# A vision block on one core: the expert choice in eight pieces, t centred earlier, the bias beside the second spread

## The chip, the core and the metric

The program runs on one core of a Trainium2 chip. The time is that of the device for one execution, in microseconds (us). The engines are PE (TensorE, with its weight loads PEld), DVE (VectorE), ACT (ScalarE), POOL (GpSimd) and SP (SyncE, whose queue issues the DMAs).

## What is computed

The input x has 2 images of 64 channels and 256 x 256 points. Four stages are added to it one after the other: a gated product of two projections, a mixture of 8 experts (2 chosen per point), a deformable convolution, and a pooled mixture of 32 experts. The change lies in the code that does the last part of the first stage and the whole second one:

```python
# stage 1, its end: t was summed over rows before, per channel
out = g * (_ln(t, ln_out_w, ln_out_b) @ W_i + b_i)      # g = sigmoid(ln(x) @ W_g + b_g)
x = x + out                                             # called x1 below
# stage 2, with n = _ln_t(x1) per point
router_probs = jax.nn.softmax(n @ router_w + router_b, axis=-1)
top_p, top_i = jax.lax.top_k(router_probs, 2)
top_p = top_p / jnp.sum(top_p, axis=-1, keepdims=True)
expert_out = jnp.einsum('bnd,edc->bnec', n, expert_w) + expert_b
x = x1 + sum over the two chosen of top_p * expert_out  # called x2 below
```

The next stage wants x2 divided by the root of its variance over the channels, which this code makes too (xr), with its sums over the points.

## The kernel before

All phases are written out by hand for each engine; semaphores order them. The phase of this change, `phase_gate_experts`, handles the points in 128 steps of 1024 (two rows of 512 points, their 64 channels in the two halves of the 128 partitions). It is a pipeline of slots. In slot j each engine does, in one fixed order, a part of several steps: step j is loaded and its t is centred, step j - 4 (`D_GATE`) goes through gate and projection, j - 5 (`D_TURN`) becomes x1, j - 12 (`D_ROWS`) has the rows of its chosen weights turned, j - 13 (`D_FETCH`) has rows and x1 fetched again, j - 14 (`D_EXPERT`) goes through the experts, j - 15 (`D_CENTRE2`) is centred as x2, j - 21 (`D_SCALE`) becomes xr. 150 slots in all: 36 unrolled, 7 turns of a loop over 12, and 30 unrolled. The order within a slot, before the change:

- PE: turn gz back (S0), g and z (banks S1, S2), `spread(t, 0)`, x2 centre (S0), `experts(t, 0)` (expert pairs 0 and 1), `spread(t, 1)`, t centre (S0), x1 centre with the router's logits (S1 and S2), the turned roots and rows (S0), `experts(t, 1)` (pair 2, bias, pair 3).
- DVE: x2 add, x1 add, in every fourth slot (phase 0, `t.j % 4 == 0`) the reciprocal of the roots and a copy, gate and z scaled, `weigh(t, 0)` (four products), in phases 0 and 1 half of the choice, the reduction of x2's squares, `weigh(t, 1)`, a copy of the logits, the reductions for t and x1, in phase 2 the end of the choice.
- ACT: squares for the variances, the sigmoid, in phase 2 the shares, copies of turned rows, the sum of xr, in phase 3 the roots.
- POOL: xr, then the bias of gate and z, then gz.
- SP: rows out, x and t in, x1 twice in (xd), x2 out, xr out, rows in four times (rows4), the roots of x2 spread (r2s).

A spread makes the weights of the chosen experts stand beside each channel: four matmuls, each with 32 rows of the array (a strip), into the banks Q to Q + 3. Weighing multiplies them with x1; the experts' matmuls add up in bank Y. The choice handles four slots' points (32 columns of 128 points) at once, in 16 numbered steps, each of which waits for the step before:

```python
def experts(t, part):
    for pair in (2 * part, 2 * part + 1):
        pe.wait_ge(weighed, ...)
        if pair == 3:
            nc.tensor.matmul(bank[:, Y, :], ebias[:, :], rows4[0:32, (t.j - D_EXPERT) % 2, :], ...)
        for half in range(2): ...
```

Of the kernel before, what the change touches and what calls it, by code (L numbers as in the profile page):

```python
# [8 lines left out]
ALU = mybir.AluOpType  # L9
# [379 lines left out]
def phase_gate_experts(nc, io, scratch, rstd, xsum):  # L389
# [3 lines left out]
    D_GATE, D_TURN, D_ROWS, D_FETCH, D_EXPERT, D_SCALE = 4, 5, 12, 13, 14, 21  # L393
    D_CENTRE2 = D_EXPERT + 1
    SLOTS_ALL = STEPS + D_SCALE + 1
    NW = 2 * C + EXPERTS + EXPERTS * C
    KT, K1, K2 = 0, 1, 2
    with Scope(nc, "ge") as s:
# [52 lines left out]
                  (rank[:, :], io["rank"]), (ebias[:, :], io["expert_b"]), (sel[:, :, :].rearrange("p a n -> p (a n)"), io["expert_sel"])]  # L451
# [69 lines left out]
        def _(sp):  # L521
# [7 lines left out]
            def slot(t):  # L529
                if scaling_group(t) and phase_of(t) == 1:  # L530
                    wait(sp, rrow_ready, groups_before(t, 3))
                    sp.dma_start(scratch["rrow"][t.j // 4 % 3], rrow[:, :]).then_inc(rrow_out, 16)
# [41 lines left out]
                if t.has(D_SCALE - 1):  # L574
                    u = (t.j - D_SCALE + 1) % 2
                    made = t.j - 5
                    wait(sp, rrow_out, 16 * (made // 4 - D_CENTRE2 // 4 + 1) + 16 * (CYCLE // 4) * t.turn)
# [13 lines left out]
        def _(pool):  # L591
# [16 lines left out]
            def slot(t):  # L608
                if t.has(D_SCALE):
                    r, u = t.j - D_SCALE, (t.j - D_SCALE) % 3  # L610
                    pool.wait_ge(r2_in[r % 2], t.count(D_SCALE, 0, 2, 32))
                    wait(pool, xr_out[u], t.count(D_SCALE, 3, 3, 32))
                    wait(pool, summed, t.count(D_SCALE, 3))
                    pool.tensor_tensor(xr[:, u, :], x2T[:, r % CYCLE, :], r2s[:, r % 2, :], ALU.mult).then_inc(xr_ready, 1)
                if t.has(D_GATE):
# [7 lines left out]
                    pool.tensor_tensor(gz[:, :, :], gate[:, :, :], z[:, :, :], ALU.mult).then_inc(gz_ready, 1)  # L623

# [3 lines left out]
        def _(pe):  # L628
# [38 lines left out]
            def slot(t):  # L667
                if t.has(D_TURN):
# [3 lines left out]
                    else:  # L672
                        pe.wait_ge(t_squared, t.count(1))
                    if t.j % 4 == 1 and t.j > 16:
# [1756 lines left out]
```

## Time and profile before

| what | before |
|---|---|
| median of 3 runs | 11734.1 us (11586.83 to 11761.79) |
| profiled execution | 11586.93 us, its span 11584.8 us |
| busy share of the span: PE, PEld, DVE, ACT, POOL | 82%, 50%, 61%, 50%, 25% |
| granted clock of TensorE, mean over the span | 0.855 |
| this phase in the span | from 1533 us (first load of x) to 3564 us (last store of xr) |

The rows below are of the one profiled execution, and times in them are microseconds from the start of its span. L653 are the spreads, L660 the bias, L663 the expert pairs, L644 all centrings and projections, L677 the turning of gz; L836 weighing, L877 the x2 add, L884 the x1 add, L827 the reductions, L901 the scalings, L847 to L868 the choice; L614 xr, L623 gz; L537 and L573 rows out and in, L532 the roots out, L542 x in; L487 is the helper that waits. The page's slices of 290 us are too coarse for a phase of 2030 us, so windows of it are used: its head (1650 to 1957), its loop (1957 to 3203), its tail (3203 to 3400) and its drain.

### The profile page before, as it was taken

How to read it: one execution, taken by the hardware profiler on the slowest of the kernel's cores; microseconds unless marked ns; L12 is line 12 of the kernel's file. 1: busy time of each engine (PE TensorE's matmuls, PEld its weight loads, DVE VectorE, ACT ScalarE, POOL GpSimd, SP SyncE). 2: the span in 40 equal slices, each digit the busy share in tenths (PEclk: the TensorE clock that was granted, in tenths of full speed). 3: DMA queues.
4: the chain of work that ended last, by engine and by line, in shares of the span. 5: the costliest groups of instructions: out<-in, count | busy, mean ns of one | idle time of the engine just before them, and what ended most of it. 6: DMA issues, size and time to landing. Idle time of an engine off the chain costs nothing. (4 is left out here: it accounts for less than half of the span.)

```text
span 11584.8 us, 226418 instructions
## 1 busy us (share of the span) xinstructions
PE 9525.0 (82%) x74361; PEld 5804.5 (50%) x74362; DVE 7109.6 (61%) x9766; ACT 5827.9 (50%) x7868; POOL 2905.9 (25%) x1766
## 2 busy tenths in 40 slices
PE   9888879888984999999999759999999999536537
PEld 6777754444441555555555425555555555335426
DVE  0777758888872777777777636666666666341242
ACT  2222222222222777777777737777777777331221
POOL 0000023333321333333333313333333333100000
PEclk8555589999995999999999968888889999668769
DMA  4222235555555222222222252222222222313515
GB/s 118 81 77 77 83 99 149 146 145 147 146 134 137 76 76 76 77 73 78 78 77 73 67 122 72 71 71 71 71 72 75 71 71 72 76 35 95 165 44 162
DMA packets 1467717, 1072.65 MB, mean 93 GB/s; under 512 B 963334, under 2 KB 1159286, under 8 KB 1466250
## 3 DMA queue, kind: packets, MB, share of 16 engines
q1 hardware_dynamic: 1446412, 1026.73, 33.0%
q10 hardware_dynamic: 20480, 33.57, 0.9%
q8 instruction: 682, 11.17, 0.4%
q14 instruction: 143, 1.17, 0.0%
HBM read 765.02 MB, written 227.73 MB: 86 GB/s over the span
## 5 line engine op out<-in xcount | busy, mean ns | idle before, releaser
L1573 DVE SCALAR_TENSOR_TENSOR sa_prod<-sa_group,sa_hat_y 120x1536 f32<-120x1536 f32 x1024 | 1795.8, 1754 | 1600.1 <-PE sa_group L1294 1595.9
L1497 POOL TENSOR_TENSOR sa_moved<-sa_moved,sa_hat_y 120x1536 f32<-120x1536 f32 x512 | 1767.0, 3451 | 2868.3 <-ACT sa_moved L1385 2868.3
L1294 PE MATMUL sa_group<-sa_hat_x,sm_sel 32*120 32x512 f32 x9216 | 1851.8, 677 | 195.0 <-issue 181.7
L1332 PEld LDWEIGHTS sa_result<-sa_prod,sa_table 120*64 120x64 f32 x24576 | 1334.5, 137 | 587.5 <-issue 391.7
L1332 PE MATMUL sa_result<-sa_prod,sa_table 120*64 120x128 f32 x24576 | 1554.7, 276 | 0.0
L1385 ACT ACTIVATE sa_moved<-sa_group 120x1536 f32<-120x1536 f32 x512 | 743.3, 1452 | 713.9 <-PE sa_group L1294 713.9
L1438 ACT ACTIVATE sa_far<-sa_xy,sa_node_x 96x512 f32<-96x512 f32 x1548 | 1022.4, 708 | 0.0
L1287 PE MATMUL sa_group<-sm_z,sm_om_w 97*96 97x512 f32 x1548 | 860.6, 700 | 117.0 <-DMA sm_om_w<-low_om_scratch 77.4
L1562 DVE SCALAR_TENSOR_TENSOR sa_hat_x<-sa_far,sa_slope 96x1024 f32<-96x1024 f32 x772 | 934.6, 1211 | 0.1
L750 ACT ACTIVATE ge_sq<-ge_bank 128x512 f32<-128x512 f32 x384 | 229.1, 597 | 1368.0 <-PE ge_bank L644 1084.2
L282 PE MATMUL pr_ppr<-pr_wc,pr_xs 64*128 64x128 f32 x4096 | 780.9, 434 | 149.5 <-DVE pr_pre L337 144.8
L1443 ACT ACTIVATE sa_slope<-sa_far,sa_slow_end 96x1024 f32<-96x1024 f32 x774 | 889.8, 1150 | 25.2
L1294 PEld LDWEIGHTS sa_group<-sa_hat_x,sm_sel 32*120 32x120 f32 x9216 | 475.5, 186 | 731.6 <-issue 715.1
L1332 PEld LDWEIGHTS sa_result<-sa_moved,sa_table 120*64 120x64 f32 x12288 | 714.2, 143 | 222.1 <-issue 222.1
L282 PEld LDWEIGHTS pr_ppr<-pr_wc,pr_xs 64*128 64x128 f32 x4096 | 708.5, 322 | 222.0 <-DVE pr_pre L337 215.9
L1332 PE MATMUL sa_result<-sa_moved,sa_table 120*64 120x128 f32 x12288 | 816.3, 285 | 0.0
L663 PE MATMUL ge_bank<-ge_prod,ge_wst 128*64 128x512 f32 x2048 | 576.8, 643 | 175.8 <-DVE ge_prod L836 164.7
L836 DVE TENSOR_TENSOR ge_prod<-ge_bank,ge_xd 128x512 f32<-128x512 f32 x1024 | 635.0, 682 | 130.0 <-PE ge_bank L653 129.5
L310 ACT ACTIVATE pr_gate<-pr_pre 128x256 f32<-128x256 f32 x512 | 213.4, 417 | 785.0 <-DVE pr_pre L337 785.0
L1287 PEld LDWEIGHTS sa_group<-sm_z,sm_om_w 97*96 97x96 f32 x1548 | 266.7, 184 | 675.8 <-issue 596.7
L337 DVE SCALAR_TENSOR_TENSOR pr_pre<-pr_ppr,norm_rstd,pr_bias 128x128 f32<-128x128 f32 x2048 | 552.8, 343 | 83.2 <-DVE pr_ab L348 69.4
L1505 POOL TENSOR_SCALAR sa_hat_x<-sa_hat_x,sa_flat_tip 96x512 f32<-96x512 f32 x516 | 356.4, 691 | 944.6 <-DVE sa_hat_x L1562 944.6
(330 smaller groups left out, 13243.7 us busy)
## 6 DMA issues: line engine op xcount, KB each, us to landing
sa_table<-table_scratch SPq DMA_DIRECT2D x774, 360.0 KB
pr_xs<-in_x SPq DMA_DIRECT2D x512, 128.0 KB, 2.6
ge_xd<-ge_x1T SPq DMA_DIRECT2D x512, 128.0 KB, 2.4
table_scratch<-su_wide SPq DMA_DIRECT2D x72, 648.0 KB
sm_z<-xr_scratch SPq DMA_DIRECT2D x262, 128.0 KB
sa_xa<-xr_scratch SPq DMA_DIRECT2D x258, 128.0 KB, 3.1
sa_xa<-x_scratch SPq DMA_DIRECT2D x258, 128.0 KB, 3.1
st_xs<-in_x SPq DMA_DIRECT2D x256, 128.0 KB, 2.6
```

Source lines behind the costliest of these rows:

```text
L282: last = nc.tensor.matmul(ppr[:, 2 * (u % 2) + half, g].rearrange("t q n -> t (q n)"), xs[half * C:half * C + C, u, g * P:g * P + P], wc[h ...
L663: last = nc.tensor.matmul(bank[halves[half], Y, :], wst[:, pair, :], prod[:, 2 * pair + half, :], start=(pair == 0), stop=(pair == 3), ski ...
L836: nc.vector.tensor_tensor(prod[:, n, :], bank[:, Q + n % 4, :], xd[:, u, n % 2, :], ALU.mult).then_inc(weighed, 1)
L1287: last = nc.tensor.matmul(group[0:ROWS3, g, kind, :], om_w[0:ZROWS, u, ROWS3 * kind:ROWS3 * kind + ROWS3], z[0:ZROWS, u, :], start=True, s ...
L1294: last = nc.tensor.matmul(group[0:KROWS, g, third, :], sel[strip, :], src(strip), start=True, stop=True)
L1332: last = nc.tensor.matmul(result[C * half:C * half + C, u, 0, P * (k % 2):P * (k % 2) + P], table[:, u, third, 2 * k + j, :], tokens[:, k] ...
L1385: nc.scalar.activation(moved[:, k], group[0:KROWS, g], ACT.Copy).then_inc(moved_ready, 1)
L1438: nc.scalar.activation(far[:, j, :], xy[:, 0, :], ACT.Abs, bias=node_x[0:ROWS3, j:j + 1], scale=2.0).then_inc(far_ready, 1)
L1443: nc.scalar.activation(slope[:, 2 * part:2 * part + 2], far[:, 2 * part:2 * part + 2], ACT.Relu, bias=slow_end[0:ROWS3], scale=-0.5).then_ ...
L1497: pool.tensor_tensor(moved[:, k], moved[:, k], hat_y[:, u], ALU.mult).then_inc(prod_pool, 1)
L1562: nc.vector.scalar_tensor_tensor(out=hat_x[:, u, 2 * part:2 * part + 2].rearrange("p j n -> p (j n)"), in0=far[:, 2 * part:2 * part + 2].r ...
L1573: nc.vector.scalar_tensor_tensor(out=prod[:, k].rearrange("p t n -> p (t n)"), in0=group[0:KROWS, g].rearrange("p t n -> p (t n)"), scalar ...
```

## The change

Experts, rows, fetch and scaling move one slot later, and the pipeline has two slots more (`SLOTS_ALL`). The choice is cut into eight pieces, two in each of four slots: one between the weighings, behind the reductions for x2 and t, and one at the end of the slot; shares come in phase 3. t is centred right behind x2, into bank S2 instead of S0, ahead of the experts' first pairs. The bias is issued ahead of the second spread's strips, which come in the order 1, 2, 3, 0. ACT does the sigmoid first and both squares behind it. POOL makes xr behind gz, and SP stores it one slot later. The bounds of several waits are adapted.

```diff
@@ -390,9 +390,10 @@

     STEPS = B * H // 4
     CYCLE, BEGIN, CYCLES = 12, 36, 7
-    D_GATE, D_TURN, D_ROWS, D_FETCH, D_EXPERT, D_SCALE = 4, 5, 12, 13, 14, 21
+    D_GATE, D_TURN, D_ROWS, D_FETCH, D_EXPERT, D_SCALE = 4, 5, 13, 14, 15, 22
     D_CENTRE2 = D_EXPERT + 1
-    SLOTS_ALL = STEPS + D_SCALE + 1
+    SCALED = D_CENTRE2 // 4
+    SLOTS_ALL = STEPS + D_SCALE + 2
...
@@ -559,11 +561,11 @@
                     for half in range(2):
                         sp.dma_start(at_step(scratch["x2"], t.step(D_CENTRE2), half),
                                      x2T[halves[half], (t.j - D_CENTRE2) % CYCLE, :]).then_inc(x2_out[u], 16)
-                if t.has(D_SCALE):
-                    u = (t.j - D_SCALE) % 3
-                    sp.wait_ge(xr_ready, t.count(D_SCALE))
+                if t.has(D_SCALE + 1):
+                    u = (t.j - D_SCALE - 1) % 3
+                    sp.wait_ge(xr_ready, t.count(D_SCALE + 1))
                     for half in range(2):
-                        sp.dma_start(at_step(scratch["xr"], t.step(D_SCALE), half), xr[halves[half], u, :]).then_inc(xr_out[u], 16)
+                        sp.dma_start(at_step(scratch["xr"], t.step(D_SCALE + 1), half), xr[halves[half], u, :]).then_inc(xr_out[u], 16)
...
@@ -606,12 +608,6 @@
             over = lambda at: bias[:, None, at:at + C].to_broadcast([P, BLK, C])

             def slot(t):
-                if t.has(D_SCALE):
...
-                    pool.tensor_tensor(xr[:, u, :], x2T[:, r % CYCLE, :], r2s[:, r % 2, :], ALU.mult).then_inc(xr_ready, 1)
...
@@ -621,6 +617,12 @@
                     pool.wait_ge(gated, t.count(D_GATE))
                     wait(pool, gz_turned, t.count(D_GATE, 1))
                     pool.tensor_tensor(gz[:, :, :], gate[:, :, :], z[:, :, :], ALU.mult).then_inc(gz_ready, 1)
+                if t.has(D_SCALE):
...
+                    pool.tensor_tensor(xr[:, u, :], x2T[:, r % CYCLE, :], r2s[:, r % 2, :], ALU.mult).then_inc(xr_ready, 1)
...
@@ -648,7 +650,9 @@

             def spread(t, part):
                 u = (t.j - D_EXPERT) % 2
-                for strip in range(4):
+                if part == 1:
+                    nc.tensor.matmul(bank[:, Y, :], ebias[:, :], rows4[0:32, u, :], start=False, stop=False, skip_group_check=True)
+                for strip in (1, 2, 3, 0):
                     rows_at = slice(32 * strip, 32 * strip + 32)
                     last = nc.tensor.matmul(bank[:, Q + strip, :], sel[rows_at, part, :], rows4[rows_at, u, :], start=True, stop=True)
                 last.then_inc(spread_mm, 1)
@@ -656,9 +660,6 @@
             def experts(t, part):
                 for pair in (2 * part, 2 * part + 1):
                     pe.wait_ge(weighed, t.count(D_EXPERT, 1, 1, 8, 2 * pair + 2) if t.j > D_EXPERT else 2 * pair + 2)
-                    if pair == 3:
-                        nc.tensor.matmul(bank[:, Y, :], ebias[:, :], rows4[0:32, (t.j - D_EXPERT) % 2, :], start=False, stop=False,
-                                         skip_group_check=True)
                     for half in range(2):
                         last = nc.tensor.matmul(bank[halves[half], Y, :], wst[:, pair, :], prod[:, 2 * pair + half, :],
...
@@ -693,24 +696,24 @@
                     else:
                         pe.wait_ge(x2_squared, t.count(D_CENTRE2, 1))
...
                     blocks(whole(S0), x2T[:, (t.j - D_CENTRE2) % CYCLE, :], centre[:, :]).then_inc(x2_centred, 1)
+                if t.has(0):
+                    pe.wait_ge(ts_in[t.j % 6], t.count(0, 0, 6, 32))
+                    if t.has(D_GATE):
+                        pe.wait_ge(z_ready, t.count(D_GATE))
+                    else:
+                        wait(pe, t_squared, t.count(0, 1))
+                    blocks(whole(S2), ts[:, t.j % 6, :], centre[:, :]).then_inc(t_centred, 1)
                 if t.has(D_EXPERT):
                     wait(pe, x2_ready, t.count(D_EXPERT, 1))
                     experts(t, 0)
                     pe.wait_ge(weighed, t.count(D_EXPERT, 1, 1, 8, 4) if t.j > D_EXPERT else 4)
                     spread(t, 1)
-                if t.has(0):
-                    pe.wait_ge(ts_in[t.j % 6], t.count(0, 0, 6, 32))
-                    if t.has(D_CENTRE2):
-                        pe.wait_ge(x2_squared, t.count(D_CENTRE2))
-                    elif t.has(D_TURN):
-                        pe.wait_ge(x1_ready, t.count(D_TURN))
-                    else:
-                        wait(pe, t_squared, t.count(0, 1))
-                    blocks(whole(S0), ts[:, t.j % 6, :], centre[:, :]).then_inc(t_centred, 1)
                 if t.has(D_TURN):
                     pe.wait_ge(x1_ready, t.count(D_TURN))
+                    if t.has(0):
+                        pe.wait_ge(t_squared, t.count(0))
                     if t.has(D_GATE):
                         pe.wait_ge(g_ready, t.count(D_GATE))
                         pe.wait_ge(z_ready, t.count(D_GATE))
...
@@ -752,18 +755,18 @@
             whole = lambda at: bank[:, at, :].rearrange("p (a k c) -> p a k c", a=1, c=C)

             def slot(t):
-                if t.has(D_CENTRE2):
-                    square(t, D_CENTRE2, K2, whole(S0), x2_centred, x2_reduced, x2_squared)
                 if t.has(D_GATE):
                     act.wait_ge(g_biased, t.count(D_GATE))
                     nc.scalar.activation(gate[:, :, :], gate[:, :, :], ACT.Sigmoid).then_inc(gated, 1)
-                if choosing(t) and phase_of(t) == 2:
+                if t.has(D_CENTRE2):
+                    square(t, D_CENTRE2, K2, whole(S0), x2_centred, x2_reduced, x2_squared)
+                if t.has(0):
+                    square(t, 0, KT, whole(S2), t_centred, t_reduced, t_squared)
+                if choosing(t) and phase_of(t) == 3:
                     act.wait_ge(odds_ready, groups_before(t, 1))
                     for n in range(2):
                         last = nc.scalar.activation(share[:, n, :], odds[:, :], ACT.Sigmoid, scale=1.0 - 2 * n)
                     last.then_inc(shared, 1)
-                if t.has(0):
-                    square(t, 0, KT, whole(S0), t_centred, t_reduced, t_squared)
                 if t.has(D_TURN):
...
                 for n in range(4 * part, 4 * part + 4):
                     nc.vector.tensor_tensor(prod[:, n, :], bank[:, Q + n % 4, :], xd[:, u, n % 2, :], ALU.mult).then_inc(weighed, 1)

-            def choose(t):
+            def choose(t, part):
                 g = groups_before(t, 2)
...
-                def largest(number, src, most, hot):
-                    step(number, nc.vector.tensor_reduce(most[:, :], src[:, :, :], AX.X, ALU.max))
-                    step(number + 1, nc.vector.tensor_tensor(eq[:, :, :], src[:, :, :], wide(most), ALU.is_equal))
-                    step(number + 2, nc.vector.tensor_tensor(eq[:, :, :], eq[:, :, :], over(rank), ALU.mult))
-                    step(number + 3, nc.vector.tensor_reduce(k1[:, :], eq[:, :, :], AX.X, ALU.max))
-                    step(number + 4, nc.vector.tensor_tensor(hot[:, :, :], over(rank), wide(k1), ALU.is_equal))
-
-                if phase_of(t) == 0:
+                def most(number, src, out):
+                    step(number, nc.vector.tensor_reduce(out[:, :], src[:, :, :], AX.X, ALU.max))
+
+                def hottest(number, src, out):
+                    step(number, nc.vector.tensor_tensor(eq[:, :, :], src[:, :, :], wide(out), ALU.is_equal))
+
+                def ranked(number):
+                    step(number, nc.vector.tensor_tensor(eq[:, :, :], eq[:, :, :], over(rank), ALU.mult))
+
+                def first(number):
+                    step(number, nc.vector.tensor_reduce(k1[:, :], eq[:, :, :], AX.X, ALU.max))
+
+                def hot(number, out):
+                    step(number, nc.vector.tensor_tensor(out[:, :, :], over(rank), wide(k1), ALU.is_equal))
+
+                at = (phase_of(t), part)
+                if at == (0, 0):
                     step(1, nc.vector.tensor_tensor(ln[:, :, :], lg[:, :, :], wide(rinv[:, K1, :]), ALU.mult))
                     step(2, nc.vector.tensor_tensor(ln[:, :, :], ln[:, :, :], over(bias[:, 2 * C:]), ALU.add))
-                    largest(3, ln, m1, h1)
-                if phase_of(t) == 1:
+                    most(3, ln, m1)
+                if at == (0, 1):
+                    hottest(4, ln, m1)
+                    ranked(5)
+                if at == (1, 0):
+                    first(6)
+                    hot(7, h1)
                     step(8, nc.vector.scalar_tensor_tensor(out=level(l2), in0=level(h1), scalar=-1e30, in1=level(ln), op0=ALU.mult, op1=ALU.add))
-                    largest(9, l2, m2, h2)
-                if phase_of(t) == 2:
+                if at == (1, 1):
+                    most(9, l2, m2)
+                    hottest(10, l2, m2)
+                if at == (2, 0):
+                    ranked(11)
+                    first(12)
+                    hot(13, h2)
+                if at == (2, 1):
+                    nc.vector.tensor_tensor(odds[:, :], m1[:, :], m2[:, :], ALU.subtract).then_inc(odds_ready, 1)
+                if at == (3, 0):
                     dve.wait_ge(shared, g + 1)
                     step(14, nc.vector.tensor_tensor(h1[:, :, :], h1[:, :, :], wide(share[:, 0, :]), ALU.mult))
                     step(15, nc.vector.tensor_tensor(h2[:, :, :], h2[:, :, :], wide(share[:, 1, :]), ALU.mult))
-                    rows_made = t.j - D_ROWS
-                    if rows_made >= 0:
+                if at == (3, 1):
+                    if t.j >= D_ROWS:
                         dve.wait_ge(w_turned, t.count(D_ROWS) if t.has(D_ROWS) else STEPS)
                     step(16, nc.vector.tensor_tensor(wcat[:, :, 1, :], h1[:, :, :], h2[:, :, :], ALU.add))
                     nc.vector.tensor_tensor(wcat[:, :, 0, :], wcat[:, :, 1, :], wide(rinv[:, K1, :]), ALU.mult).then_inc(w_chosen, 1)
...
@@ -902,12 +929,12 @@
                                                 r.to_broadcast([P, BLK, C]), ALU.mult).then_inc(done, 1)
                 if t.has(D_EXPERT):
                     weigh(t, 0)
-                if choosing(t) and phase_of(t) < 2:
-                    choose(t)
-                if choosing(t) and phase_of(t) == 2:
-                    nc.vector.tensor_tensor(odds[:, :], m1[:, :], m2[:, :], ALU.subtract).then_inc(odds_ready, 1)
                 if t.has(D_CENTRE2):
                     reduce(t, D_CENTRE2, K2, x2_squared, x2_reduced)
+                if t.has(0):
+                    reduce(t, 0, KT, t_squared, t_reduced)
+                if choosing(t):
+                    choose(t, 0)
                 if t.has(D_EXPERT):
                     weigh(t, 1)
                 if t.has(D_TURN):
@@ -915,13 +942,10 @@
                     dve.wait_ge(x1_centred, t.count(D_TURN))
                     src = bank[:, S1:S1 + 2, 0:4 * (C + EXPERTS)].rearrange("p a (k n) -> p a k n", k=4)
                     nc.vector.tensor_copy(lg[:, at:at + BLK, :].rearrange("p (a k) e -> p a k e", a=2), src[:, :, :, C:]).then_inc(lg_ready, 1)
-                if t.has(0):
-                    reduce(t, 0, KT, t_squared, t_reduced)
-                if t.has(D_TURN):
                     reduce(t, D_TURN, K1, x1_squared, x1_reduced)
-                if choosing(t) and phase_of(t) == 2:
-                    choose(t)
-                if t.has(D_SCALE + 1) and phase_of(t) == 1:
+                if choosing(t):
+                    choose(t, 1)
+                if t.has(D_SCALE + 1) and (t.j - D_SCALE - 1) % 4 == 3:
                     first = t.j - D_SCALE - 4
                     dve.wait_ge(summed, t.count(D_SCALE, 1))
```

## Rows read from the trace of the kernel before

**Rows 1.** L884 alone in head and loop; length, busy DVE (count), clock, DMA share, GB/s.

```profile
1650.00:1957.00 307.00, 14.33 (x21) 0.97 0.52 139
1957.00:3203.00 1246.00, 56.69 (x83) 0.97 0.55 146
```

**Rows 2.** Waits of PE in the loop: us in total, times, longest.

```profile
PE ge_bank L663 <- DVE ge_prod L836: 102.5, 125, 2.7
```

**Rows 3.** PE in time, two slots; start, length, idle before in brackets.

```profile
2002.62 0.65 PE L677 MATMUL ge_bank<-ge_ident,ge_gz 128*128 128x128 f32 x4
...
2007.63 2.27 PE L663 MATMUL ge_bank<-ge_prod,ge_wst 128*64 128x512 f32 x8 [0.41 <-DVE ge_prod L836]
2009.83 1.14 PE L653 MATMUL ge_bank<-ge_rows,ge_sel 32*128 32x512 f32 x8
2010.90 1.16 PE L644 MATMUL ge_bank<-ge_centre,ge_ts 128*128 128x128 f32 x8
...
2014.09 1.12 PE L660 MATMUL ge_bank<-ge_rows,ge_ebias 32*128 32x512 f32 x2
...
2016.15 0.66 PE L677 MATMUL ge_bank<-ge_ident,ge_gz 128*128 128x128 f32 x4
...
2022.14 2.27 PE L663 MATMUL ge_bank<-ge_prod,ge_wst 128*64 128x512 f32 x8 [1.39 <-DVE ge_prod L836]
...
2029.37 1.08 PE L663 MATMUL ge_bank<-ge_prod,ge_wst 128*64 128x512 f32 x4 [1.59 <-DVE ge_prod L836]
```

**Rows 4.** DVE in time, the same two slots.

```profile
2006.28 2.48 DVE L836 TENSOR_TENSOR ge_prod<-ge_bank,ge_xd 128x512 f32<-128x512 f32 x4 [0.50 <-PE ge_bank L653]
...
2011.04 2.48 DVE L836 TENSOR_TENSOR ge_prod<-ge_bank,ge_xd 128x512 f32<-128x512 f32 x4 [1.68 <-PE ge_bank L653]
...
2016.42 0.69 DVE L877 TENSOR_TENSOR ge_x2T<-ge_bank,ge_x1T 128x512 f32<-128x512 f32 x1 [1.42 <-PE ge_bank L663]
...
2017.63 0.74 DVE L889 RECIPROCAL ge_rinv<-ge_sd 128x96 f32<-128x96 f32 x1
2018.52 1.05 DVE L892 COPY ge_rs<-norm_rstd 128x32 f32 x1
...
2023.64 1.38 DVE L855 TENSOR_TENSOR ge_ln<-ge_ln,ge_bias 128x256 f32<-128x256 f32 x1
...
2025.51 0.43 DVE L848 TENSOR_TENSOR ge_eq<-ge_ln,ge_m 128x256 f32<-128x256 f32 x1
```

**Rows 5.** SP in time: from one load of xs to the next.

```profile
2285.49 1.23 SPq L542 DMA_DIRECT2D ge_xs<-in_x  x2
...
2299.18 0.54 SPq L542 DMA_DIRECT2D ge_xs<-in_x  x1
```

**Rows 6.** Waits of SP in the loop, then the head, then the tail.

```profile
SPq L487 <- ACT ge_rows L775: 21.1, 13, 3.6
SPq L532 <- ACT ge_rrow L780: 14.6, 14, 2.4
...
SPq L537 <- ACT ge_rows L775: 40.8, 15, 6.1
...
SPq L537 <- ACT ge_rows L775: 31.5, 9, 7.9
```

**Rows 7.** POOL by line in the loop: busy, mean ns, idle before with releasers.

```profile
L614 POOL TENSOR_TENSOR ge_xr<-ge_x2T,ge_r2s 128x512 f32<-128x512 f32 x83 | 105.7, 1273 | 683.0 <-DMA ge_r2s<-rrow_scratch 676.4 <-ACT ge_junk L787 6.7
```

**Rows 8.** POOL in time: a slot of the loop, and the drain.

```profile
2023.46 1.28 POOL L623 TENSOR_TENSOR ge_gz<-ge_gate,ge_z 128x512 f32<-128x512 f32 x1 [0.59 <-POOL ge_z L619]
...
3530.03 1.26 POOL L614 TENSOR_TENSOR ge_xr<-ge_x2T,ge_r2s 128x512 f32<-128x512 f32 x1 [9.77 <-DMA ge_r2s<-rrow_scratch]
...
3561.32 1.26 POOL L614 TENSOR_TENSOR ge_xr<-ge_x2T,ge_r2s 128x512 f32<-128x512 f32 x1 [5.11 <-DMA ge_r2s<-rrow_scratch]
```

**Rows 9.** PE in time, filling: two slots without experts begin.

```profile
1624.13 1.09 PE L677 MATMUL ge_bank<-ge_ident,ge_gz 128*128 128x128 f32 x4 [4.14 <-ACT ge_rows L775]
...
1634.26 1.09 PE L677 MATMUL ge_bank<-ge_ident,ge_gz 128*128 128x128 f32 x4 [3.68 <-ACT ge_rows L775]
```

More of the change, by code:

```diff
@@ L530, in slot @@
                 if scaling_group(t) and phase_of(t) == 1:
-                    wait(sp, rrow_ready, groups_before(t, 3))
+                    wait(sp, rrow_ready, groups_before(t, SCALED))
                     sp.dma_start(scratch["rrow"][t.j // 4 % 3], rrow[:, :]).then_inc(rrow_out, 16)
@@ L576, in slot @@
                     made = t.j - 5
-                    wait(sp, rrow_out, 16 * (made // 4 - D_CENTRE2 // 4 + 1) + 16 * (CYCLE // 4) * t.turn)
+                    wait(sp, rrow_out, 16 * (made // 4 - SCALED + 1) + 16 * (CYCLE // 4) * t.turn)
                     wait(sp, xr_ready, t.count(D_SCALE - 1, 2))
@@ L623, in slot @@
                     pool.tensor_tensor(gz[:, :, :], gate[:, :, :], z[:, :, :], ALU.mult).then_inc(gz_ready, 1)
+                if t.has(D_SCALE):
+                    r, u = t.j - D_SCALE, (t.j - D_SCALE) % 3
+                    pool.wait_ge(r2_in[r % 2], t.count(D_SCALE, 0, 2, 32))
+                    wait(pool, xr_out[u], t.count(D_SCALE, 3, 3, 32))
+                    wait(pool, summed, t.count(D_SCALE, 3))
+                    pool.tensor_tensor(xr[:, u, :], x2T[:, r % CYCLE, :], r2s[:, r % 2, :], ALU.mult).then_inc(xr_ready, 1)
             run(pool, slot)
@@ L672, in slot @@
                     else:
-                        pe.wait_ge(t_squared, t.count(1))
-                    if t.j % 4 == 1 and t.j > 16:
-                        pe.wait_ge(rrow_ready, groups_before(t, 3))
+                        wait(pe, x1_ready, t.count(D_TURN, 1))
+                    if t.j % 4 == 1 and t.j > 4 * SCALED + 4:
+                        pe.wait_ge(rrow_ready, groups_before(t, SCALED))
                     for q in range(4):
@@ L683, in slot @@
                     blocks(whole(S1), xs[:, (t.j - D_GATE) % 4, :], both(wg)).then_inc(g_mm, 1)
+                    if t.j <= D_TURN:
+                        pe.wait_ge(t_squared, t.count(0, 1))
                     blocks(whole(S2), ts[:, (t.j - D_GATE) % 6, :], both(wi)).then_inc(z_mm, 1)
@@ L723, in slot @@
                 if t.has(D_ROWS) or scaling_group(t) and phase_of(t) == 0:
-                    if t.has(0):
-                        pe.wait_ge(t_squared, t.count(0))
+                    if t.j >= D_CENTRE2:
+                        pe.wait_ge(x2_squared, t.count(D_CENTRE2) if t.has(D_CENTRE2) else STEPS)
                     else:
-                        pe.wait_ge(x2_squared, t.count(D_CENTRE2) if t.has(D_CENTRE2) else STEPS)
+                        pe.wait_ge(x1_ready, t.count(D_TURN))
                 if phase_of(t) == 0 and scaling_group(t):
@@ L776, in slot @@
                 if phase_of(t) == 0 and scaling_group(t):
-                    act.wait_ge(r_turned, groups_before(t, 3))
-                    if t.j // 4 > 4:
-                        act.wait_ge(rrow_out, 16 * groups_before(t, 4))
+                    act.wait_ge(r_turned, groups_before(t, SCALED))
+                    if t.j // 4 > SCALED + 1:
+                        act.wait_ge(rrow_out, 16 * groups_before(t, SCALED + 1))
                     nc.scalar.activation(rrow[:, :], bank[0:32, S0, P:2 * P], ACT.Copy).then_inc(rrow_ready, 1)
@@ L884, in slot @@
                     nc.vector.tensor_tensor(x1T[:, r % CYCLE, :], bank[:, S0, :], xs[:, r % 4, :], ALU.add).then_inc(x1_ready, 1)
-                if phase_of(t) == 0 and 4 <= t.j <= STEPS + D_CENTRE2 + 4:
+                if phase_of(t) == 0 and 4 <= t.j <= STEPS + D_CENTRE2:
                     dve.wait_ge(rooted, groups_before(t))
-                    if t.j // 4 > 4:
-                        dve.wait_ge(r_turned, groups_before(t, 4))
+                    if t.j >= 12:
+                        dve.wait_ge(w_chosen, groups_before(t, 2) if t.j // 4 <= 35 else 33)
+                    if t.j // 4 > SCALED + 1:
+                        dve.wait_ge(r_turned, groups_before(t, SCALED + 1))
                     nc.vector.reciprocal(rinv[:, :, :].rearrange("p a k -> p (a k)"), sd[:, :, :].rearrange("p a k -> p (a k)")).then_inc(inverted, 1)
```

12 lines of the change are left out of this document (4 added, 8 removed).

## The prediction

> **What bounds the kernel now.** I read the stage table first. The change touches one phase, the gated product and the first experts, which takes 2030 of 11584.8 us; the other phases keep their instructions. Its slots up to 35 are unrolled (the head), 84 run in a loop, and some 13 full ones are unrolled behind it (the tail); then it drains. [rows 1] counts one x1 add (L884) a slot: 307 / 21 = 14.6 us a slot in the head, 1246 / 83 = 15.0 in the loop. The granted clock is 0.97 in both (1 is the level of 2.4 GHz), so the clock isn't the story.
>
> Next the waits. In the loop PE waits above all for one thing, the weighed products that DVE hands to the expert matmuls: 102.5 us in 125 waits [rows 2], 1.2 us a slot. The timeline of PE shows where. A slot without choice runs from one turning of gz to the next, 2002.62 to 2016.15: 13.53 us with one wait of 0.41 [rows 3], so PE's own work is 13.1 us. In the slot of phase 0 that follows, PE waits 1.39 and 1.59 us [rows 3]: DVE has a reciprocal, a copy and then the first half of the choice ahead of each weighing [rows 4]. So PE and DVE alone would say that up to 1.2 us a slot, some 150 us, can be had.
>
> The third view changes that. The queue that issues the DMAs (SP) has 19 or 20 to issue in every slot. In a loop slot where it waits for nothing it takes from 2285.49 to 2299.18, 13.69 us [rows 5], the issues and the address arithmetic between them. Over the loop its two large waits, both for ScalarE's turned rows and roots, make 21.1 + 14.6 = 36 us of 1246 [rows 6]. **In the loop SP is fuller than PE**: 1210 / 83 = 14.6 us a slot without these waits, the pause where the loop turns included. In the unrolled head and tail, where addresses are constants, its wait for the rows alone is 40.8 and 31.5 us [rows 6], in fewer slots: there it has room.
>
> **The change part by part.**
>
> The choice in eight pieces. The sixteen steps on DVE, 0.42 us each where nothing disturbs them [rows 4], are neither fewer nor more. Before, seven stand between the two weighings in phase 0 and six in phase 1; now three (two in phase 3), and the other piece stands behind the last reduction. Between the weighings DVE now has two reductions (0.7 each) and 1.0 to 1.4 us of choice. In a slot without choice the second weighing began 4.76 us after the first (2006.28 to 2011.04, [rows 4]), of which 2.48 is the first itself, and now it begins later, by the two PE steps below: 2.3 + 1.0 + 1.05 = 4.3 us are open for 2.4 to 2.8 us of work. Cover: PE's run of t centre, two expert pairs and the spread. The second piece, at most 0.9 us, precedes the x2 add of the next slot, which waited 1.42 us for PE in the same slot [rows 4]. But the reduction of x1, which stands before it, now waits alone for ScalarE (the reduction of t used to fill that gap), and ends when it did. I charge 0.15 us a slot.
>
> t centred ahead of the experts. The same eight matmuls, 1.16 us with about 0.15 under their neighbours [rows 3], move from behind the second spread into the place where PE waits 0.41 to 1.39 us for the first weighing. They need z scaled, which DVE does ahead of that weighing. So the wait at the first pair goes, and the second spread starts 0.6 us later in a slot without choice, earlier in phase 0.
>
> The bias. It is 1.12 us long [rows 3], some 1.05 from start to next start, on PE alone, between the last two pairs. In its new place it and strips 1 to 3 use different rows of the array, but strip 0 reads the same 32 rows and must follow. Four strips together take 1.07 us (2009.83 to 2010.90, [rows 3]), so the spread with the bias takes two rounds, 2.1 us, as much as bias and spread took apart. PE saves nothing; bounds are 0 and 1.05 us a slot, and I take 0 because of the shared rows. The second weighing starts 1.05 us later and the last pair no longer stands behind the bias, which cancels.
>
> POOL's product for xr behind gz. It waited 676 us in the loop for its DMA at the head of POOL's queue, ahead of the gate [rows 7], and moves to where the data is there. It now follows gz at once. A step of the choice that meets a POOL product takes 1.38 us and not 0.43 (L855 at 2023.64 beside L848 two steps on, [rows 4]; gz ran from 2023.46, [rows 8]), so about one step a slot loses 0.95 us in the piece between the weighings: 2.4 to 2.8 becomes 3.3 to 3.7 of the 4.3 open. The Trainium skill, on the page SBUF — State Buffer, section Who interferes with whom, has it that a VectorE instruction with two SBUF inputs and a GpSimd one that reads SBUF exclude each other for the whole instruction; the trace agrees. By that rule with no cover, one block a slot, the price would be 0.95 x 128 = 122 us, an estimate, and the sum below 75 - 122, so 47 us slower; that is the road of the slower rival. I take 0 for the cover above.
>
> SP. Its DMAs stay as many and in the same order; the store of xr belongs to the step before, so SP no longer waits for this slot's POOL. Nothing is taken from its 14.6 us. Behind SP stand the rows that the first spread needs, so where PE gets faster than SP the wait reappears on PE ahead of that spread.
>
> One slot more. A fill slot without experts takes 10.1 us (1624.13 to 1634.26, [rows 9]): +10. In the drain six xr start from 3530.03 to 3561.32, 6.26 us apart [rows 8], because store and next load wait for the same product; with the store a slot later two are in flight: about 3.1 each, -18.
>
> Sum. A slot of phases 1 to 3 becomes 13.1 + 0.15, about 13.3. In phase 0 the reciprocal and copy (2017.63 to 2019.57 [rows 4]) delay the first weighing by about 1.3: 14.7. Mean 13.7. Head 21 x 0.9 = 19; tail, taken like the head, 13 x 0.9 = 12; in the loop PE would reach 13.7 too but SP can't: there I take SP's two waits, 36. **36 + 19 + 12 + 18 - 10 = 75 us.** The profiled execution took 11586.9 (span 11584.8), so 11512 against it. It is the fastest of what is shown; the median is 11734.1, 147 above it. Against that, which a new median is likeliest to resemble, the forecast is 11734 - 75 = 11659.
>
> **The rivals.** *SP shrinks with PE*: part of its issue time may be pressure that eases when the slots are even. For: a slot without waits is 13.69 us [rows 5] and the mean 14.6, so SP too has bad slots. Against: the 13.69 is no less than PE's 13.7. Then the loop goes to about 13.9 with its turns: 84 x 1.1 = 92 instead of 36, in all about 130 us, 11604; with a bias that does overlap 150, 11584.
>
> *Slower*: DVE becomes the bound through POOL. DVE's round without waits, estimated from its timeline, of which [rows 4] are a part, is two weighings 4.8, four scalings and adds 2.4, three reductions 2.1, the gap before the third 0.75, the choice 2.1, its share of the reciprocal 0.4, copies and signals 0.7: 13.3. Each step caught by gz or xr adds 0.95. Up to 1.7 us a slot, nearly two steps, the slot stays under 15.0; with two it is 15.2 everywhere, 0.2 x 128 = 26, with 10 of fill and the 18 of the drain 18 us slower, 11752; a third caught step makes it 140 us. For: gz and xr now touch and cover 2.5 us. Against: the open time of 4.3 us takes one block whole, and a block needs POOL's 1.3 us to fall on a step.
>
> *It does nothing*: the bias saves nothing, the loop stays with SP at 15.0, head and tail gain what fill costs: 0 to 25 us, 11720.
>
> **How the numbers follow.** Forecast 0.5, SP shrinks 0.22, slower 0.13, nothing 0.15. All four lie between -1.3 and +0.3 per cent. What moves the measured time more is the spread of 175 us between runs of the same kernel. The range takes the gain of 130 against the fast end (11587 - 130 = 11457) and the slower rival against the median: 11450 to 11770. A measurement of this kernel tells about 2 per cent from no change, 235 us; no case reaches it without that spread: faster 0.03, same 0.94, slower 0.03.
>
> **What would show it.** Right: in the loop PE's waits for the products fall from 102 us to under 30, and SP's two waits from 36 to near 0, with new waits of PE for the rows' DMA ahead of the first spread; slots of the head at 13.7; bias plus second spread 2.1 us from start to next start; xr in the drain some 3 us apart. Wrong: the loop well under 14.4 us a slot, or DVE's steps of choice at 1.3 us twice a slot and the second weighing waiting for DVE and not for PE.

## Result, and the profile after

| | before | changed |
|---|---|---|
| median of 4 runs | 11729.3 | 11142.7 us |
| runs | 11586.8, 11724.4, 11734.1, 11761.8 | 11138.9, 11141.1, 11144.4, 11322.8 us |
| profiled execution (span) | 11586.9 (11584.8) | 11141.1 (11139.2) us |
| gated phase | 2032.3 | 1942.0 us |
| sampling, image 0 / image 1 | 2889.6 / 3053.7 | 2883.0 / 2706.0 us |

The ratio is 0.9537, 95% interval 0.9429 to 0.9645: faster, and far below the forecast's range. (The first phase, which no kernel here touches, took 272 us in seven of the profiled executions, 353 in two and 448 in five for a reason that stays open, and the runs of most kernels, the medians too, lie about as far apart, so what follows compares phases.) The gated phase is `phase_gate_experts`, the one that was changed; the sampling is the deformable convolution behind it, one pass for each image. Between the two profiled executions, both with a short one, 446 us went: 90 in the changed phase, 348 in the second image's sampling and 7 in the first's, whose code the diff doesn't touch.

The sampling first: the stretches of its two passes in the kernel before, with busy times of PE, its weight loads, DVE, ACT and POOL, then granted clock, DMA share and GB/s, and the same of the changed kernel.

```profile
3713.60:6603.20 2889.60, 2681.17 (x25874) 1481.11 (x25874) 2060.46 (x1607) 2263.04 (x2579) 1062.23 (x525) 0.96 0.29 76
6850.90:9904.60 3053.70, 2836.53 (x25874) 1538.65 (x25874) 2060.87 (x1607) 2263.83 (x2579) 1062.01 (x525) 0.90 0.27 72
```

```profile
3621.60:6504.60 2883.00, 2684.47 (x25874) 1483.25 (x25874) 2060.32 (x1607) 2262.66 (x2579) 1061.47 (x525) 0.96 0.29 76
6752.30:9458.30 2706.00, 2587.84 (x25874) 1453.57 (x25874) 2060.12 (x1607) 2262.39 (x2579) 1061.87 (x525) 1.00 0.30 79
```

The same instructions, the same work of DVE, ACT and POOL; only PE's busy time and its clock differ. Next, the queue that fetches instructions, in the page's list of queues (packets, MB, share): before, then changed.

```profile
q8 instruction: 682, 11.17, 0.4%
```

```profile
q8 instruction: 403, 6.60, 0.3%
```

By the times of these packets, 286 fell in each pass before (a pass is 32 turns of PE's loop over jobs: 7 in the first and 9 in each of the 31 others, give or take one), 286 and **7** after. Each packet is 11.17 MB / 682 = 16.4 KB, a block of 256 instructions of 64 bytes as compiled. Then what PE waited for in the second pass, before and changed; "issue" is time in which it waited for nothing that the profile shows.

```profile
PE sa_group L1294 <- issue: 83.9, 31, 3.0
...
PE sa_group L1287 <- issue: 39.6, 31, 2.2
```

```profile
PE sa_group L1318 <- ACT sa_mask L1420: 103.0, 128, 0.9
PE sa_group L1311 <- DMA sm_om_w<-low_om_scratch: 39.1, 1, 39.1
```

Before, every one of 31 turns back to the loop's start costs PE 2.7 + 1.3 us in which it waits for no engine; after, "issue" is gone from the list. The trace shows where the time goes: the branch that closes the loop (L1343) lasts 3.3 to 3.8 us at these 31 turns, and 0.08 at the last, which isn't taken; in the changed kernel's second pass (L1367) it lasts 0.21 to 0.25. One such turn of the kernel before, at 8010.4, in time and in stretches of 10 us:

```profile
8014.30 2.07 PE L1294 MATMUL sa_group<-sa_hat_x,sm_sel 32*120 32x512 f32 x6 [2.79 <-issue]
8017.34 5.28 PE L1287 MATMUL sa_group<-sm_z,sm_om_w 97*96 97x512 f32 x6 [0.97 <-issue]
```

```profile
8000.00:8010.00 10.00, 10.00 (x130) 6.71 (x128) 9.43 (x7) 9.21 (x11) 4.16 (x2) 1.00 0.32 93
8010.00:8020.00 10.00, 6.24 (x38) 2.92 (x35) 2.29 (x3) 3.17 (x4) 2.66 (x2) 0.68 0.28 56
8020.00:8030.00 10.00, 10.00 (x30) 2.60 (x30) 3.77 (x4) 5.95 (x6) 1.45 (x1) 0.50 0.39 116
8030.00:8040.00 10.00, 10.00 (x96) 6.18 (x92) 7.02 (x5) 5.44 (x7) 3.47 (x1) 0.79 0.01 2
8040.00:8050.00 10.00, 9.21 (x96) 5.44 (x93) 5.87 (x6) 7.68 (x10) 4.31 (x3) 1.00 0.15 27
```

PE stands 3.8 of 10 us, and the granted clock goes to 0.50, the level of 1.2 GHz, and is at 1.00 again in the stretch from 8040 (0.68 and 0.79 are means of stretches in which it changed). The six L1287 matmuls take 5.28 us; in the changed kernel's second pass they take 2.82 (L1311 at 7532.93). So the pass lost 83.9 + 39.6 = 123.5 us standing and 2836.5 - 2587.8 = 249 by slower matmuls; 24 us less of waiting for ACT (79 for 103) come off, and 348 is left. In the first pass before it is 98 us standing and 93 by slower matmuls, and the pass is 184 longer than 2706.

Now the gated phase. Its x1 add (L884 before, L909 now) in head, loop and tail, to hold against [rows 1]:

```profile
1649.10:1929.70 280.60, 14.29 (x21) 0.99 0.56 149
1929.70:3169.90 1240.20, 57.18 (x84) 0.97 0.56 148
3169.90:3329.20 159.30, 8.16 (x12) 1.00 0.60 157
```

That is 13.4, 14.8 and 13.3 us a slot. PE's waits in the loop (against [rows 2]), then SP's (against [rows 6]):

```profile
PE ge_bank L657 <- DMA ge_rows<-rows_scratch: 80.1, 55, 3.3
PE ge_bank L678 <- issue: 19.6, 6, 3.7
PE ge_bank L664 <- DVE ge_prod L839: 8.5, 19, 0.6
```

```profile
SPq L575 <- PE ge_bank L664: 5.7, 19, 0.5
SPq L556 <- DVE ge_prod L839: 3.8, 10, 0.5
SPq L534 <- ACT ge_rrow L783: 0.7, 1, 0.7
```

PE hardly waits for products any more but for the rows that SP sends, and SP for almost nothing. Bias with second spread (against [rows 3]), and POOL's xr in the drain (against [rows 8]):

```profile
1843.11 0.69 PE L654 MATMUL ge_bank<-ge_rows,ge_ebias 32*128 32x512 f32 x1
...
1845.02 1.25 PE L646 MATMUL ge_bank<-ge_wcr,ge_x1T 128*128 128x144 f32 x8
```

```profile
3455.52 1.26 POOL L625 TENSOR_TENSOR ge_xr<-ge_x2T,ge_r2s 128x512 f32<-128x512 f32 x1 [9.54 <-DMA ge_r2s<-rrow_scratch]
...
3471.45 1.26 POOL L625 TENSOR_TENSOR ge_xr<-ge_x2T,ge_r2s 128x512 f32<-128x512 f32 x1 [1.36 <-DMA ge_r2s<-rrow_scratch]
```

### The profile page after: what moved, and what is told of

Read it like the earlier page. It is cut to its first block and busy times, and to the rows that moved or that the text cites. A ratio compares the mean times of both kernels' runs of the same rounds, so it can differ in the third digit from the quotient of the medians.

```text
span 11139.2 us, 226466 instructions
## 1 busy us (share of the span) xinstructions
PE 9225.2 (83%) x74360; PEld 5744.1 (52%) x74361; DVE 7022.1 (63%) x9766; ACT 5822.8 (52%) x7867; POOL 2899.5 (26%) x1766
## 5 line engine op out<-in xcount | busy, mean ns | idle before, releaser
L1318 PE MATMUL sa_group<-sa_hat_x,sm_sel 32*120 32x512 f32 x9216 | 1760.8, 646 | 102.1 <-issue 88.7
L1311 PE MATMUL sa_group<-sm_z,sm_om_w 97*96 97x512 f32 x1548 | 782.4, 645 | 77.5 <-DMA sm_om_w<-low_om_scratch 77.5
L1356 PEld LDWEIGHTS sa_result<-sa_moved,sa_table 120*64 120x64 f32 x12288 | 683.3, 138 | 201.9 <-issue 201.9
L1356 PE MATMUL sa_result<-sa_moved,sa_table 120*64 120x128 f32 x12288 | 781.3, 277 | 0.0
L664 PE MATMUL ge_bank<-ge_prod,ge_wst 128*64 128x512 f32 x2048 | 533.6, 615 | 59.3 <-DVE ge_prod L839 35.2
L1311 PEld LDWEIGHTS sa_group<-sm_z,sm_om_w 97*96 97x96 f32 x1548 | 245.4, 172 | 583.3 <-issue 504.1
```

Of the source, the lines that this page charges most:

```text
L1311: last = nc.tensor.matmul(group[0:ROWS3, g, kind, :], om_w[0:ZROWS, u, ROWS3 * kind:ROWS3 * kind + ROWS3], z[0:ZROWS, u, :], start=True, s ...
L1318: last = nc.tensor.matmul(group[0:KROWS, g, third, :], sel[strip, :], src(strip), start=True, stop=True)
L1356: last = nc.tensor.matmul(result[C * half:C * half + C, u, 0, P * (k % 2):P * (k % 2) + P], table[:, u, third, 2 * k + j, :], tokens[:, k] ...
```

## Experiments: where the sampling's time comes from

My theory: PE's loop over jobs, 1700 instructions, stays in PE's instruction memory or is fetched anew each turn by where it begins against the blocks of 256. The change moved everything behind it by 34 instructions. (A start below is the place of the loop's first instruction in PE's program.) The rivals: a state of the chip, or something that the changed phase leaves behind. The first four kernels add nothing but instructions that don't wait (two waits make one instruction):

```diff
             run(pe, slot)
+            for _ in range(120):
+                pe.wait_ge(loads, LOADED)
```

This is b_pad60; the others have 318 and 400 waits there, and the last 250, with 314 more ahead of the second image's setup.

**b_pad60.** 

> The kernel before with 60 instructions more on PE, each a wait on a semaphore that has long been passed, behind the last matmul of the gated phase; nothing else differs. Theory (place of the code): PE's loop over the jobs of the sampling, 1700 instructions, is fetched anew in every turn or stays in PE's instruction memory, by where it begins against the blocks of 256 instructions; from the times at which blocks were fetched in the straight code I reckon that 60 more put the second image's loop where it stays and the first image's where it doesn't. Then the second pass takes 2706 us and not 3054, with some 7 blocks fetched in it and not 286; the first stays between 2880 and 3055 with 286; the gated phase stays at 2032; the kernel takes 11240 to 11410 against 11587 to 11762. Rival 1 (a state of the chip or of the clock that the run falls into, or something that the changed phase leaves behind): nothing changes, 11587 to 11762, 286 blocks in each pass. Rival 2 (waits cost what they take): 60 x 0.05 = 3 us slower.

**b_pad159.** 

> The same kernel before with 159 such instructions in the same place. Theory (place of the code): now the first image's loop is the one that stays (some 7 blocks, 2706 us) and the second image's doesn't (286 blocks, 2880 to 3055); the gated phase stays at 2032; the kernel takes 11230 to 11410. Rival 1 (state of the chip, or what the changed phase leaves): 11587 to 11762. A third idea, that the second pass alone can be fast (something that the first pass warms up), would show no pass, or only the second, at 2706.

**a_pad200.** 

> The changed kernel with 200 such instructions behind the gated phase on PE: both loops of the sampling are where I reckon that they are fetched anew in each turn. Theory (place of the code): 286 blocks in both passes, each 2880 to 3055 us; the gated phase keeps its 1942 us; the kernel takes 11320 to 11670, so that against the kernel before little more than the gated phase's 90 us is left. Rival 1 (the change itself made the second pass fast): 11139 plus 10 us, second pass 2706.

**a_pad125_157.** 

> The changed kernel with 125 such instructions behind the gated phase and 157 more ahead of the second image's setup, so that I reckon both loops of the sampling to stay in PE's instruction memory. Theory (place of the code): 7 blocks or so in each pass, both 2706 us, the kernel 11139 - 177 = 10962, with up to 14 us for the waits themselves, and no spread of 140 to 180 us from run to run any more. Rival 1: 11139 to 11323 as the changed kernel.

Measured, with the loop's start modulo 256 as counted in the compiled program with its branch labels, and each pass's blocks and time (the compiled program has one instruction more behind the gated phase than asked for):

| kernel | start, image 0 | blocks, us | start, image 1 | blocks, us |
|---|---|---|---|---|
| before | 165 | 286, 2889.6 | 65 | 286, 3053.7 |
| changed | 199 | 286, 2883.0 | 99 | 7, 2706.0 |
| b_pad60 | 226 | 286, 2863.6 | 126 | 6, 2705.5 |
| b_pad159 | 69 | 6, 2709.3 | 225 | 286, 2890.5 |
| a_pad200 | 144 | 7, 2704.4 | 44 | 286, 2863.2 |
| a_pad125_157 | 69 | 7, 2704.4 | 126 | 7, 2705.6 |

60 idle instructions took 348 us out of the second pass of the kernel before; 159 moved the gain to the first pass, and a_pad200 took it out of the changed kernel's second pass. In all six the loop's branch lasts 3.3 to 4.2 us a turn in passes with 286 blocks and 0.21 to 0.25 in the others. That rules out the rivals. The ratios to the kernel before are 0.9748 (0.9555 to 0.9942), 0.9715 (0.9682 to 0.9747), 0.9639 (0.9563 to 0.9716) and 0.9575 (0.9278 to 0.9873): as whole programs all four are unclear, so the phases and the blocks carry the argument. I missed a_pad200: I had reckoned both its loops to be fetched anew, but had left the branch labels out of the count; how far luck helped the other three, which came out on the same short count, can't be told. With the labels the starts that stay (69 to 144) lie on one arc, between 65 and 165, which don't; a loop of 1700 touches seven blocks, not eight, from 7 x 256 - 1700 + 1 = 93 of 256 starts, and such an arc fits between these. Where on the circle it lies (it would begin at 66 to 69) is read off these runs and not derived, and so is it open why a fetched pass costs 157 us more from one start and 348 from another. And I had put the spread between runs on the sampling; in a_pad125_157 it is still there (10988 to 11156).

**a_fold**, the theory without any reckoning of places:

```diff
+            number, pairs = (lambda Y, X: 2 * Y + X), (lambda Y, X: Y)
+            after = lambda Y, X: (Y + (X + 1) // 2, (X + 1) % 2)
...
-            with pe.Fori(0, JOBS_Y) as Y:
-                for X in range(JOBS_X):
+            with pe.Fori(0, JOBS // 2) as Y:
+                for X in range(2):
```

> The changed kernel with PE's loop over the jobs of the sampling written for two jobs a turn and not four: the same matmuls in the same order, 64 turns of 850 instructions and not 32 of 1700. Theory (place of the code): a loop of 850 fits into PE's instruction memory wherever it begins, so both passes take 2706 us, plus at most 32 x 0.3 = 10 us for the turns, with a handful of blocks fetched; the kernel 11141 - 177 = 10964 to 10984. Rival (place is only a stand-in for something else in the padded kernels): one pass stays at 2865 to 3055, the kernel at 11120 to 11160.

Measured 10961.2 us in the profiled execution (ratio 0.9411, 0.9285 to 0.9537, unclear). Its stretches of the gated phase and of the two passes:

```profile
1532.70:3474.40 1941.70, 1702.92 (x10158) 953.48 (x10158) 1518.61 (x2754) 528.34 (x1171) 644.34 (x514) 0.96 0.54 144
3622.30:6327.40 2705.10, 2587.61 (x25874) 1453.54 (x25874) 2060.35 (x1607) 2262.78 (x2579) 1062.45 (x525) 1.00 0.30 79
6574.60:9279.90 2705.30, 2587.59 (x25874) 1453.52 (x25874) 2060.38 (x1607) 2262.78 (x2579) 1062.66 (x525) 1.00 0.30 79
```

Both passes at the clock of 1.00, from starts (199 and 19) of which the first had been a bad one for 1700 instructions; the branch lasts 0.21 to 0.23 us at each of the 63 turns. The kernels below are all built on this one.

## Experiments: what bounds the gated phase

**f_xd** takes the copies of x1 off SP:

```diff
                     square(t, 0, KT, whole(S2), t_centred, t_reduced, t_squared)
+                if t.has(D_FETCH):
...
+                    for half in range(2):
+                        for copy in range(2):
+                            act.dma_start(xd[halves[copy], u, half, :], x1T[...]).then_inc(xd_in[u], 16)
```

> The kernel with the loop of two jobs a turn, and in the gated phase the four copies of x1 per slot (xd, 4 of SP's 19 issues) go out from ScalarE's queue, in the place where ScalarE waits 5.9 us a slot for DVE. PE's program is the same. Theory of the prediction (in the gated loop SP is the bound): SP loses some 2.2 us a slot, PE's 80 us of waits for the rows' DMA go to under 10, the loop falls from 14.76 us a slot to PE's 13.3 to 13.6, the phase from 1942 to 1835 to 1865. Rival (PE's own fetching, or the rows' way through DRAM, is the bound and SP only close to it): the phase stays within 15 us of 1942.

Gated phase 1877.1 us, ratio 0.9354 (0.9229 to 0.9479, unclear): SP was the bound, but the phase is 12 us over the range expected. In the loop ScalarE's sigmoid of the choice now came late behind its DMAs, 50.4 us in 21 times.

**f_xd2** sends the copies behind that sigmoid. 

> As f_xd, but ScalarE sends the four copies of x1 behind its sigmoid of the choice and not ahead of it; there they delayed it, and DVE waited 33.0 us for it in the loop. Theory (SP was the bound of the changed loop, what f_xd left over is this delay): the gated phase falls from 1877 to 1840 to 1860, SP waits over 100 us in the loop, the kernel goes to 10860 to 10880 in the runs with a short first phase. Rival (slots 0 and 3 are held by DVE's own chain): 1870 to 1880.

Gated phase 1856.2 us; median 10882.8, ratio 0.9289 (0.9184 to 0.9394). This kernel beats both. The 86 us that it takes off a_fold's phase all lie in the loop (1240.1 to 1153.8, 13.7 a slot). PE's waits in its loop, then SP's:

```profile
PE ge_bank L657 <- DVE ge_prod L839: 20.6, 39, 0.6
PE ge_bank L671 <- issue: 20.4, 6, 3.8
```

```profile
SPq L534 <- ACT ge_rrow L783: 56.4, 22, 5.2
SPq L489 <- ACT ge_rows L778: 40.9, 50, 3.5
```

**b_fold_xd2** has both edits on the kernel before. 

> The kernel before with the loop of two jobs a turn and with the copies of x1 sent from ScalarE's queue (behind its sigmoid of the choice). Theory (before the change PE and DVE set most of the loop, SP had 36 us of waits in it, so little is hidden behind SP): both sampling passes 2706, the gated phase 2000 to 2030 and not 2032; the kernel 11587 - 184 - 348 - 15 = 11040. Rival (SP was already the bound before): the gated phase 1930 to 1970.

Gated phase 2038.4 us against 2032.3: nothing gained (a little over the expected range), though SP got its room; its loop takes 1268.5 us, where the three traces of the unchanged phase have 1250 to 1268. The ratio, 0.9472 (0.9358 to 0.9586), is the sampling's. PE's waits in the loop, then SP's:

```profile
PE ge_bank L656 <- DVE ge_prod L836: 113.7, 124, 1.7
```

```profile
SPq L487 <- ACT ge_rows L775: 152.0, 56, 4.9
SPq L532 <- ACT ge_rrow L780: 82.2, 21, 5.9
```

So before the change SP wasn't the bound of the loop: with its copies moved it waits 234 us there, and PE waits for products as ever. (That the copies cost ScalarE something which ate a small gain isn't excluded.) After the change it was, by 1941.7 - 1856.2 = 86 us.

**f_choice_back** undoes the spreading of the choice:

```diff
-                if at == (0, 1):
                     hottest(4, ln, m1)
...
-                if at == (1, 1):
                     most(9, l2, m2)
```

> The kernel with the loop of two jobs a turn, the choice put back to seven steps in slot 0 and six in slot 1 between the weighings; t centre and bias stay where the change put them. Theory of the prediction (SP bounds the loop, DVE only head and tail): slots 0 and 1 of head and tail become some 1.2 us longer, 17 x 1.2 = 20 us, the loop hides it: gated phase 1950 to 1970 and not 1942. Rival (the spread choice is what brought the gain, in the loop too): 64 slots x 1.2 = 77, phase 2010 to 2030.

Gated phase 1965.7, 24 us longer than a_fold, as the theory had it: head and tail 23 longer, the fill 7, the loop 7 shorter. It has no interval; its median was 11167.7.

**f_xd2_choice_back**, the same with SP out of the way. 

> As f_xd2, with the choice put back to seven and six steps between the weighings. With SP's fullness the return of the choice cost 24 us. Theory (SP hid the rest in the loop): without it the phase is 60 to 100 us longer than f_xd2, 1910 to 1950. Rival (the spread choice is worth 24 us wherever SP stands): 1870 to 1885.

Gated phase 1948.5, 92 us longer than f_xd2; ratio 0.9365 (0.9259 to 0.9470). The loop has 61 of these. The spread choice is worth 92 us, of which SP hid 68.

**f_t_back** centres t behind the second spread again, in bank S0:

```diff
-                    blocks(whole(S2), ts[:, t.j % 6, :], centre[:, :]).then_inc(t_centred, 1)
...
                     spread(t, 1)
+                    blocks(whole(S0), ts[:, t.j % 6, :], centre[:, :]).then_inc(t_centred, 1)
```

> The kernel with the loop of two jobs a turn, t centred behind the second spread again, in bank S0, its reduction behind the copy of the logits; choice and bias stay as changed. Theory of the prediction: PE's wait at the first pair comes back, 0.4 us a slot without a choice and more in slot 0; in head and tail 34 x 0.4 to 0.8 = 14 to 27 us, in the loop SP hides it: gated phase 1955 to 1970. Rival (t centre is what brought the gain in the loop): 128 x 0.6 = 77, phase 2010 to 2030.

Gated phase 1950.5, 9 us longer than a_fold, less than either expected; ratio 0.9445 (0.9342 to 0.9549, unclear). By stretch the theory did better than its sum: the head is 18 us longer and the tail 7, 25 of the 14 to 27 expected, but the fill is 13 shorter, which nobody had expected, and the loop 3. It wasn't tried with SP out of the way.

**f_xd2_bias_back** has the bias ahead of pair 3 again. 

> As f_xd2, with the bias back on PE between the last two pairs of experts. Theory of the prediction, as the timeline after corrects it (spread and bias 1.91 us together and not 2.1, so 0.2 us saved a slot): the phase 15 to 30 us longer than f_xd2. Rival 1 (nothing saved, as predicted): within 8 us of f_xd2. Rival 2 (the strips run fully beside the bias, 1.05 us a slot): 110 to 135 us longer.

Gated phase 1878.6, 22.4 us or 0.18 a slot longer than f_xd2; ratio 0.9305 (0.9200 to 0.9411).

## Why the prediction was wrong, and where it was right

**The step that failed** is in its first part: "the other phases keep their instructions". They do, and I took that to mean that they keep their time, so 9550 of 11585 us stood outside the sum. The 348 us are there: the change made PE's program 34 instructions longer ahead of the sampling, and the second image's loop came to lie where it stays in PE's instruction memory. No term, rival or bound could show this. The trace of before held a sign of it, 682 blocks fetched and PE standing for "issue" once a turn; which way 34 instructions would move the loop it didn't tell. That they moved it to a good place is luck: the change was not made for it, and 200 more idle instructions took the gain from the second pass and gave the first pass one.

The Trainium skill, on the page Runtime: NRT & Kernel Launch, section Instruction fetch mechanics, has it that PE's instruction memory holds 2048 instructions, refilled in blocks of 256, and that a taken branch to a target outside the current window of two pages stalls until the target's page is fetched. The runs agree on the size of a packet (16.4 KB) and on the stall (a branch of 3.3 to 4.2 us against 0.21). The same section of the Trainium skill calls the cost of crossing a block's border mostly hidden; the trace agrees, as nine blocks a turn were fetched and PE stood for "issue" only at the turn. On the window of two pages the measurements decide otherwise: a loop that touches seven blocks stays for 31 turns, with a branch of 0.21 to 0.25 us.

**The changed phase** gave 90 us where 75 were forecast (b_pad60 and b_pad159, with before's phase unchanged, had it at 2020.6 and 2034.8, so it is known to some 14, most of it in the loop; four traces of the changed phase lie between 1941.7 and 1945). By stretch, from x1 add to x1 add:

| stretch | forecast | measured |
|---|---|---|
| head, 21 slots | -19 | 308.9 to 280.6: -28 |
| loop, 84 slots | -36 | 1258.2 to 1240.2: -18 |
| tail, 12 slots | -12 | 180.0 to 159.3: -21 |
| fill and drain | +10 - 18 = -8 | 119.1 + 166.0 to 117.4 + 144.5: -23 |

- *SP as the bound*: right of the changed loop, in each sign that I named (products 102 to 8.5, SP's two waits 36 to 0.7, 80 us of new waits for the rows), and f_xd2 shows it. "In the loop SP is fuller than PE" was wrong of the loop before (b_fold_xd2). And its bound is 14.8 us a slot and not 14.6, hence 18 and not 36: the 36 us of waits didn't all go, as SP's waits in the new loop still add up to 10 us, (1240.2 - 10.4) / 84 = 14.6 without them, and without all its waits, the small ones too, SP had been at 14.5. With SP's load eased (f_xd2) the loop runs at 13.7 a slot, the value forecast for PE alone.
- *Slots of head and tail*: 13.4 and 13.3 for the forecast 13.7. On PE, from one turning of gz to the next, a slot of phases 1 to 3 takes 12.9 to 13.1 (13.07 from 1848.74 to 1861.82) for the forecast 13.3, and one of phase 0 14.3 for 14.7. PE's own work is less than the 13.1 that I took: the first two pairs run in 1.87 us from start to next start with their products all there (1841.24 to 1843.11), against 2.11 (1863.78 to 1865.89 before), and bias and spread take 1.91 for 2.12.
- *Bias*: the value taken, 0, was near but not right: f_xd2_bias_back has it at 0.18 us of the 1.05 between the bounds, 22 us in all that the sum had put at nothing.
- *POOL*: as forecast, one step beside its products was long (L856 at 1855.96, 1.35 us, with xr from 1855.75 to 1857.02), and the second weighing followed without a wait at 1858.26. The cover was used up, though: the last pairs then waited 0.31 us for the products. The slower rival, two caught steps in every slot, didn't come.
- *Drain*: five gaps of xr in 15.9 us, 3.2 each for 3.1. The slot more that I charged with 10 us doesn't show as a loss: the fill is 1.7 us shorter and the drain, with two slots more in the pipeline, 21.5.
- *t centre*: 25 us in head and tail (f_t_back), as the wait of 0.4 to 1.4 that it fills suggests; against it stands a fill 13 us longer, which I had not seen and which stays unexplained.

## What to carry to other kernels

Before holding the rest of a program constant, look whether a loop in it fetches its code anew: count blocks on the instruction queue per turn, and look at PE's "issue" and at the branch, for there any edit ahead can move time that isn't its own. Such a loop is best made shorter, as here by half for 178 us more. (The gated loop, some 2070 instructions, is another: in all traces here its branch lasts 3.3 to 5.2 us at each of its 6 turns. A shorter one wasn't tried.) And a gain that a full queue hides isn't lost: the same edit was worth 24 us with SP full and 92 with four issues a slot moved to an engine that waited.

## What was not expected of the hardware

- A stall of some 3 to 4 us at a loop's turn cost once to twice its length again through the clock (93 us behind 98 in the first pass before, 249 behind 123.5 in the second): 0.68, 0.50 and 0.79 granted in the three stretches from 8010 to 8040. Where the loop stays, the pass has a mean of 1.00.
- Turns of the sampling loop come in few lengths: 83.7 us where nothing is fetched, and 86 to 90 or 93 to 96 where nine blocks are.
